# The skip term of a fused Mamba layer moved from TensorE to ScalarE, and three small edits at the stage ends

## The chip, the cores and the metric

The kernel runs on one core of a Trainium2 chip. The metric is the device time of one execution in microseconds (us); the verdict goes by medians of several runs. A core has five engines, each of which runs its own instructions in the order in which they stand: TensorE (PE; its weight loads are PEld in the profile), VectorE (DVE), ScalarE (ACT), GpSimd (POOL) and SyncE (SP), which issues most of the transfers (DMA). Engines wait for one another on semaphores only.

## What is computed

Four graph layers, each behind a layer norm and added to the 5000 x 128 node features. The change touches the first three:

```python
h = relu(layernorm(x));  x = x + L0(h)        # masked by labels: adj * (y @ y.T), rows normalised, 0.9 * sums + 0.1 * h0
h = relu(layernorm(x));  x = x + mamba(h)     # the second layer, below
h = relu(layernorm(x));  x = x + L2(h)        # hyperbolic: norms, artanh, tanh, then adj @ x_tangent
...
h = layernorm(relu(adj @ h @ gcn_w + gcn_b)) * ln_g + ln_b
xc, z = split(h @ w_in);  u = silu(conv4(xc) + conv_b)      # 256 channels each
dbc = u @ w_xp
dt = softplus(dbc[:, :8] @ w_dt + b_dt);  B = dbc[:, 8:24];  C = dbc[:, 24:]
hst[t] = exp(dt[t] * A) * hst[t-1] + dt[t] * B[t] * u[t]    # 16 states per channel, over all nodes in turn
ys[t] = hst[t] @ C[t]
y = (ys + u * D_skip) * silu(z);   out = y @ w_out
```

The adjacency is 5000 x 5000 in fp32 with entries 0 and 1. The skip term is `u * D_skip`, one factor for each of the 256 channels.

## The kernel before

**Stages.** Setup and first layer norm (to 46 us of the span), the masked layer (`aggregate_masked`, to 467), the fused second layer (`mamba`, to 1163), the hyperbolic chain (to 1193), its sums over neighbours (to 1372) and a tail. The nodes stand in 40 tiles of 128, in 10 blocks of 512. The masked layer reads the adjacency once and writes an 8-bit copy of it to DRAM (`adj_compact`), which the later layers read as `bits`.

**From the masked layer to mamba.** Sums over neighbours are matmuls of `h_halves` against the bits; `h_halves` holds each fp32 value as two fp16 halves, made by VectorE in five groups of eight tiles (`split`, a cast and a subtraction of 128 x 1024 elements each, L205 and L207). At the end of the masked layer GpSimd adds h0 and the sums to the features (L492, L495). A stage ends for all engines together; only then does mamba's SP fetch the first bits (`bits_load`, four DMAs for each block), and `layernorm_last` splits.

**mamba in chunks.** Ten chunks `c` of 512 nodes, 16 states `n` each, as two halves of 128 channels (unit `u` = 2n + h). For every unit ScalarE computes the decay exp(dt * A) (L1380) into one of three buffers, and VectorE scans 512 nodes (L1448). For every state GpSimd computes dt * B * u (`bx`, L1154, 128 x 1024), VectorE or GpSimd multiplies the states with C into `ps` (L1456, L1179), and TensorE adds `ps` up in the PSUM tile `y_bank`, nodes by channels, by eight fp32 transposes (`add_one`, L1603). The skip term goes into the same sums first: `skip_input` at n = 2 (L1595), eight matmuls of u with the diagonal matrix `diag_skip`, whose `start` clears the bank; the profile records them as 16. At the chunk's end VectorE multiplies with silu(z) (`gate`, L1463, into `yg`), and TensorE transposes `yg` back and multiplies by w_out in the next chunk.

**The front.** While chunk c runs, the inputs of chunk c + 1 are made on the same engines, at fixed places in their order: statistics on VectorE at n = 1, a root refined by GpSimd behind bx(6) (L1138), ScalarE's normalisation at u = 10 (L1236), TensorE's transposes, ScalarE's `h_t` at u = 13 (L1246), TensorE's convolution of each half at n = 5 and 6 (L1552), silu on ScalarE at u = 16 and 19 (with table loads), `project_u` (L1567) and the step size's logits (L1572) on TensorE, softplus in four ScalarE operations for each half (L1280 to L1286), and the step size on GpSimd. In chunks 0 to 7 TensorE also makes the sums over neighbours of block c + 2, 80 matmuls (L1626) strewn over the states by the table `FILL`. Block 0's sums and the front of chunk 0 come before the chunks with little beside them. Chunk 8 has a front but no sums, chunk 9 neither. ScalarE also gives back PSUM banks, saves states (L1371) and so on.

**Hyperbolic chain.** About 30 us of small VectorE operations, 128 x 40 each, with ScalarE in between. `artanh` takes two logs from ScalarE and a series of nine VectorE operations on the same input.

## Time and profile before

| what | value |
|---|---|
| median of 3 runs (lowest, highest) | 1390.66 us (1390.34, 1390.69) |
| profiled execution: time, span | 1391.41 us, 1389.3 us |
| mean granted TensorE clock | 0.927 of full speed |
| busy in the span | PE 1091.0 (79%), DVE 1061.9 (76%), ACT 831.5 (60%), POOL 629.7 (45%) |
| mamba, steady chunk, gate to gate | 61.42 us |

The profile is that of one execution. A timeline lists operations in order with start and duration; in brackets stands the idle time of the engine ahead of an operation and what released it. Operations of one line that follow each other at once are put into one row with their count. Line numbers are those of the kernel before.

### The profile page before, as it was taken

The page shows a single profiled execution, that of the slowest core. Times are in us where ns is not written, and L with a number is a line of the kernel's source. Part 1 is how long each engine was busy: PE and PEld are TensorE (multiplying, and loading weights), DVE is VectorE, ACT ScalarE, POOL GpSimd, SP SyncE. Part 2 cuts the span into 40 slices and gives each one's busy share as a digit, 9 for nine tenths or more (in the row PEclk, how much of TensorE's full clock was granted, in tenths as well). Part 3 has the DMA queues.
Part 4 walks back from the last instruction along what each step waited for, and adds up shares of the span by engine and source line. Part 5 has one row for each costly group of instructions (what it writes and reads, how often), then busy time and mean ns, then how long its engine had stood idle before and what let it go on. Part 6 is the DMA issues. An engine that isn't in the chain of part 4 may idle for free. (4 is left out here: it accounts for less than half of the span.)

```text
span 1389.3 us, 21821 instructions
## 1 busy us (share of the span) xinstructions
PE 1091.0 (79%) x7014; PEld 727.3 (52%) x7064; DVE 1061.9 (76%) x1399; ACT 831.5 (60%) x1583; POOL 629.7 (45%) x428
## 2 busy tenths in 40 slices
PE   0466677666677688999999999999978572699995
PEld 0233444333443334565665666566655562588884
DVE  7888898888898506999998989899897974633333
ACT  2766677666677135766776777676776632533333
POOL 3012112112112108998988989898897940000000
PEclk9998998998998899999999999999997785799998
DMA  9588898888897316435353443525322204255551
GB/s 277 212 308 313 338 341 307 307 321 312 336 338 266 129 51 227 131 107 173 96 169 114 147 134 111 173 78 175 106 78 93 76 16 161 61 165 164 166 166 35
DMA packets 66931, 252.84 MB, mean 182 GB/s; under 512 B 8392, under 2 KB 9168, under 8 KB 54032
## 3 DMA queue, kind: packets, MB, share of 16 engines
q1 hardware_dynamic: 49584, 220.56, 46.8%
q10 hardware_dynamic: 17280, 31.46, 6.0%
q8 instruction: 33, 0.54, 0.2%
q14 instruction: 34, 0.28, 0.1%
HBM read 219.88 MB, written 32.11 MB: 181 GB/s over the span
## 5 line engine op out<-in xcount | busy, mean ns | idle before, releaser
L1448 DVE TENSOR_TENSOR_SCAN agg<-ps,state_fast,bx_fast 128x512 f32<-128x512 f32 x320 | 391.5, 1266 | 73.9 <-ACT ps L1380 37.2
L1154 POOL TENSOR_TENSOR bx_fast<-dtu_fast,bbc_fast 128x1024 f32<-128x1024 f32 x160 | 374.0, 2367 | 24.2 <-DVE agg L1448 11.9
L1380 ACT ACTIVATE ps<-dts_fast,decay_fast 128x512 f32<-128x512 f32 x320 | 217.9, 686 | 104.1 <-DVE agg L1448 96.9
L400 DVE TENSOR_TENSOR masked<-bits,ps 128x1024 bf16<-128x1024 fp8e4 x200 | 235.6, 1218 | 24.1 <-DVE bits L391 20.4
L438 PE MATMUL ps<-h_halves,masked 128*128 128x257 f16 x1600 | 232.1, 292 | 11.0 <-DVE masked L400 10.3
L357 ACT ACTIVATE sign_out<-adj 128x2048 bf16<-128x2048 uint32 x100 | 190.2, 1902 | 37.3 <-DVE bits L391 30.3
L777 PE MATMUL ps<-h_halves,bits_l 128*128 128x257 f16 x1600 | 178.7, 275 | 33.5 <-DVE h_halves L668 33.5
L426 PE MATMUL ps<-y_block,yt 16*128 16x512 bf16 x400 | 82.5, 417 | 154.6 <-DVE masked L400 90.3
L1626 PE MATMUL ps<-bits_fast,h_halves 128*128 128x512 fp8e4 x800 | 194.3, 385 | 11.3 <-DMA bits_fast<-adj_compact 10.8
L438 PEld LDWEIGHTS ps<-h_halves,masked 128*128 128x128 bf16 x1600 | 148.3, 103 | 87.1 <-issue 42.7
L777 PEld LDWEIGHTS ps<-h_halves,bits_l 128*128 128x128 fp8e4 x1600 | 156.8, 98 | 55.4 <-DVE h_halves L668 33.8
L1603 PE MATMUL ps<-ident,ps_fast 128*128 128x128 f32 x1280 | 168.0, 282 | 8.5 <-DVE ps_fast L1456 6.9
L1603 PEld LDWEIGHTS ps<-ident,ps_fast 128*128 128x128 f32 x1280 | 154.3, 146 | 19.7 <-issue 6.9
L1456 DVE TENSOR_TENSOR ps_fast<-agg,ps 128x1024 f32<-128x1024 f32 x120 | 144.0, 1200 | 14.7 <-remote 10.5
L1626 PEld LDWEIGHTS ps<-bits_fast,h_halves 128*128 128x128 f16 x800 | 77.0, 99 | 110.0 <-issue 39.1
L391 DVE TENSOR_SCALAR bits<-adj 128x2048 fp8e4<-128x2048 f32 x100 | 128.6, 1286 | 4.3 <-issue 3.9
L426 PEld LDWEIGHTS ps<-y_block,yt 16*128 16x128 bf16 x400 | 19.2, 92 | 205.8 <-DVE masked L400 126.3
L1179 POOL TENSOR_TENSOR ps_fast<-agg,cbc_fast 128x1024 f32<-128x1024 f32 x40 | 94.8, 2369 | 0.0
L1552 PE MATMUL ps<-h_t_fast,conv_w_fast 128*128 128x512 f32 x160 | 73.1, 599 | 8.8 <-ACT h_t_fast L1246 7.9
L488 POOL TENSOR_TENSOR agg<-agg,l_r 128x512 f32 (+1 forms) x10 | 10.4, 1041 | 140.3 <-DVE l_r L414 140.3
L485 POOL TENSOR_SCALAR h_block<-h_block 128x512 f32<-128x512 f32 x10 | 16.4, 1641 | 118.2 <-DMA h_block<-in_L_gnn_h 118.2
L806 DVE TENSOR_TENSOR tail_s_blk<-ps,low_l 128x256 f32<-128x256 f32 x20 | 8.2, 420 | 80.7 <-ACT low_l L793 80.7
(289 smaller groups left out, 1246.6 us busy)
## 6 DMA issues: line engine op xcount, KB each, us to landing
adj<-in_adj SPq DMA_DIRECT2D x100, 1024.0 KB, 6.8
bbc_fast<-b_rows SPq DMA_DIRECT2D x80, 512.0 KB, 4.4
adj_compact<-bits ACTq DMA_DIRECT2D x100, 256.0 KB, 5.3
bits_fast<-adj_compact SPq DMA_DIRECT2D x40, 640.0 KB, 4.5
bits_l<-adj_compact SPq DMA_DIRECT2D x40, 640.0 KB, 4.0
cbc_fast<-b_rows SPq DMA_DIRECT2D x40, 256.0 KB, 4.8
x_cur<-in_x SPq DMA_DIRECT2D x5, 512.0 KB, 5.8
h_block<-in_L_gnn_h SPq DMA_DIRECT2D x10, 256.0 KB, 5.2
```

What stands on the lines that cost most here:

```text
L357: act.activation(junk[:, k % 2, :], adj[:, k % RING, :].bitcast(U32), ACT.Sign, accum_out=m.nz[:, bass.ds(ib * NCH + k, 1)]).then_inc(coun ...
L391: dve.tensor_scalar(bits[:, r, :], adj[:, r, :], 1.0, None, ALU.is_equal, saturate=False).then_inc(bits_ready, 1)
L400: dve.tensor_tensor(masked[:, q % 4, :, :], bits[:, r, j * 2 * W:(j + 1) * 2 * W].rearrange("p (s n) -> p s n", s=2), m.acc[2 + q % 2][:, ...
L426: mm = pe.matmul(m.acc[2 + q % 2][:, s, :], y16[rows, (2 * q + s) * P:(2 * q + s + 1) * P], yb[rows, :], start=True, stop=True)
L438: mm = pe.matmul(m.acc[it // 2][:, it % 2, 0:HW], masked[:, q % 4, s, it * P:(it + 1) * P], m.hh[:, 2 * q + s, 0:HW], start=(q + s == 0), ...
L777: mm = pe.matmul(m.acc[2 * par + it // 2][:, it % 2, 0:HW], bits[:, k, j * W + it * P:j * W + (it + 1) * P], m.hh[:, k * QT + j, 0:HW], st ...
L1154: pool.tensor_tensor(bx[:, n % LAG, :, :], dtu[:, :, :], bbc[:, n // 2 % 4, n % 2, :].unsqueeze(1).to_broadcast([P, 2, W]), ALU.mult).then ...
L1380: act.activation(da[u % 3], dts[:, q, h, :], ACT.Exp, scale=decay[:, h * ST + n:h * ST + n + 1]).then_inc(a_ready, 1)
L1448: dve.tensor_tensor_scan(hs[:, n % LAG, h, :], da[u % 3], bx[:, n % LAG, h, :], state[:, u:u + 1], ALU.mult, ALU.add).then_inc(scan_done, 1)
L1456: dve.tensor_tensor(ps[:, n % LAG, :, :], hs[:, n % LAG, :, :], c_bank.unsqueeze(1).to_broadcast([P, 2, W]), ALU.mult).then_inc(p_ready, 1)
L1603: mm = pe.matmul(y_bank[:, h, t * P:(t + 1) * P], ps[:, n % LAG, h, t * P:(t + 1) * P], m.ident[:, :], start=False, stop=(n == ST - 1 and ...
L1626: mm = pe.matmul(agg_bank, m.hh[:, j, half * D:(half + 1) * D], bits[:, k, jq * W:(jq + 1) * W], start=(e == 0), stop=(e == 2 * T - 1), sk ...
```

## The change

- **Skip term.** `skip_terms` on ScalarE at u = 12 writes u * D_skip into `yg` (two Copy operations with a factor for each partition); `skip_input` stands at n = 9 and adds `yg` to the sums by eight fp32 transposes. The wait for the gate of the chunk before, and the `start` that clears the bank, go to the first `add_one`. `diag_skip` and its making in setup go.
- **End of the masked layer.** SP fetches block 0's bits after the last load of h0, into a buffer that mamba now shares (`agg_bits`), and VectorE splits the first two of the five groups (`EARLY` = 2) in the masked stage's last step, once their sums' readers are done.
- **Chunk 0's front.** silu, the last log of softplus, the step size and the first bx work on halves of 128 x 512; the first decay is issued early; the first two scans wait for the halves.
- **Tables.** Block 1's sums, which run beside the front of chunk 0, have a table of their own (`FIRST_FILL`).
- **Hyperbolic chain.** The series of `artanh` is issued ahead of the wait for ScalarE's logs, at two places.

```diff
+        dve.sem_inc(high_ready, EARLY)
+        dve.sem_inc(halves_ready, EARLY)
...
-        split(0)
+        split(EARLY)
...
-        for g in range(1, T // GT):
+        for g in range(EARLY + 1, T // GT):
...
+                sp.wait_ge(bits_out[k], 16 * (NCH // RING + 1))
+            for k in range(4):
+                sp.dma_start(first_bits[:, k, :].bitcast(BF16),
+                             m.adj8[0, :, k * QT * W // 2:(k + 1) * QT * W // 2]).then_inc(first_bits_in[k], 16)
...
+                        last = act.activation(m.agg[:, bass.ds(ib * BT + (t - BT), 1), :].rearrange("p a d -> p (a d)"), at(t), ACT.Relu,
+                                              scale=n_rstd[:, t:t + 1], bias=n_shift[:, t:t + 1])
+                    last.then_inc(n_done, 1)
...
+            dve.wait_ge(n_done, NB - 1)
+            dve.wait_ge(masked_used, NB * NPAIR + 4)
+            for g in range(EARLY):
+                at = slice(g * GT, (g + 1) * GT)
+                dve.tensor_copy(m.hh[:, at, 0:D], m.agg[:, at, :]).then_inc(split_step, 1)
+                dve.wait_ge(split_step, 2 * g + 1)
+                dve.tensor_tensor(m.hh[:, at, D:2 * D], m.agg[:, at, :], m.hh[:, at, 0:D], ALU.subtract).then_inc(split_step, 1)
+            dve.wait_ge(split_step, 2 * EARLY)
...
+        def artanh_series(n):
...
+        artanh_series(norm[:, OF_X])
         dve.wait_ge(for_dve, 6)
         artanh(norm[:, OF_X], S("at_x"))
...
+            for k in range(4):
+                bits_load(1, k)
...
+            def first_step_size():
+
+                for h in range(2):
+                    pool.wait_ge(first_ln, h + 1)
+                    pool.tensor_tensor(dts[:, 0, h, :], dts[:, 0, h, :], soft[:, h, :], ALU.add).then_inc(first_dt, 1)
+                    pool.wait_ge(first_dt, 2 * h + 1)
+                    pool.tensor_tensor(dtu[:, h, :], dts[:, 0, h, :], us[:, 0, h, :], ALU.mult).then_inc(first_dt, 1)
+                pool.wait_ge(first_dt, 4)
+                pool.sem_inc(dt_ready, 2)
+                pool.wait_ge(bbc_in[0], 16)
+                for h in range(2):
+                    pool.tensor_tensor(bx[:, 0, h, :], dtu[:, h, :], bbc[:, 0, 0, :], ALU.mult).then_inc(first_dt, 1)
+                pool.wait_ge(first_dt, 6)
+                pool.sem_inc(bx_ready, 1)
+
...
-                if h == 1:
+                if isinstance(f, int) and f == 0:
+                    act.wait_ge(soft_step, 2 * h + 2)
+                    act.activation(soft[:, h, :], soft[:, h, :], ACT.Ln, bias=1.0).then_inc(first_ln, 1)
+                    if h == 1:
+                        act.wait_ge(first_ln, 2)
+                        act.sem_inc(soft_step, 1)
+                elif h == 1:
                     act.wait_ge(soft_step, 5 * f + 4)
...
+            def skip_terms(c, q):
+
+                act.wait_ge(u_ready, c + 1)
+                for h in range(2):
+                    act.activation(yg[:, h, :], us[:, q, h, :], ACT.Copy, scale=skip[:, h:h + 1]).then_inc(skip_ready, 1)
...
+                        if u:
+                            decay_of(c, q, u)
+                    else:
+                        if u == 0:
+                            act.wait_ge(dt_ready, 2 * c + 1)
                         act.wait_ge(scan_done, c * UN + (u - 2 if u >= 3 else (-1, 0, -2)[u]))
-                    act.activation(da[u % 3], dts[:, q, h, :], ACT.Exp,
-                                   scale=decay[:, h * ST + n:h * ST + n + 1]).then_inc(a_ready, 1)
+                        decay_of(c, q, u)
                     front_last(c, q, u)
                     if h == 1 and n >= 2:
                         save_state(c, n - 2)
...
+                    if u == 12:
+                        skip_terms(c, q)
...
             for u in range(UN):
+                if u == 30:
+                    act.wait_ge(first_dt, 1)
+                    decay_of(0, 0, 0)
...
-                dve.wait_ge(bx_ready, c * ST + (n + 1))
+                if not (isinstance(c, int) and c == 0 and n == 0):
...
+                    if isinstance(c, int) and c == 0 and n == 0:
+                        dve.wait_ge(first_dt, 5 + h)
...
             def skip_input(c, q):
 
-                if not (isinstance(c, int) and c == 0):
+                pe.wait_ge(skip_ready, 2 * c + 2)
+                for h in range(2):
+                    for t in range(BT):
+                        pe.matmul(y_bank[:, h, t * P:(t + 1) * P], yg[:, h, t * P:(t + 1) * P], m.ident[:, :],
+                                  start=False, stop=False, is_transpose=True, skip_group_check=True)
+
+            def add_one(c, n):
+
+                multiplied(pe, c, n)
+                if n == ADD_ORDER[0] and not (isinstance(c, int) and c == 0):
                     pe.wait_ge(gated, c)
                 for h in range(2):
                     for t in range(BT):
-                        pe.matmul(y_bank[:, h, t * P:(t + 1) * P], us[:, q, h, t * P:(t + 1) * P], diag_skip[:, h, :],
-                                  start=(t == 0), stop=False, skip_group_check=True)
-
-            def add_one(c, n):
-
-                multiplied(pe, c, n)
-                for h in range(2):
-                    for t in range(BT):
                         mm = pe.matmul(y_bank[:, h, t * P:(t + 1) * P], ps[:, n % LAG, h, t * P:(t + 1) * P], m.ident[:, :],
-                                       start=False, stop=(n == ST - 1 and t == BT - 1), is_transpose=True, skip_group_check=True)
+                                       start=(n == ADD_ORDER[0] and t == 0), stop=(n == ST - 1 and t == BT - 1), is_transpose=True, skip_group_check=True)
...
             FILL = (2, 18, 8, 4, 0, 0, 0, 6, 2, 4, 8, 4, 12, 8, 4, 0)
 
+            FIRST_FILL = (2, 18, 8, 4, 0, 4, 0, 6, 12, 4, 8, 4, 4, 4, 2, 0)
...
                         transpose_y(c - 1, n - 2)
-                    if n == 2:
+                    if n == 9:
                         skip_input(c, q)
```

The silu halves of chunk 0 (u = 16 and 19) are `first_half_silu` and `second_half_silu`, one ScalarE operation of 128 x 512 each. Around the skip term, in a chunk that runs in the steady state, ScalarE's order before, from the normalisation to `h_t`:

```order
L1236 ACTIVATE by_node_fast<-by_node_fast,shift_fast,rstd_fast 128x128 x4
L1380 ACTIVATE ps<-dts_fast,decay_fast 128x512
L1371 ACTIVATE state_fast<-agg 128x2
L1331 ACTIVATE y_t_fast<-ps 128x512
L1380 ACTIVATE ps<-dts_fast,decay_fast 128x512 x2
L1371 ACTIVATE state_fast<-agg 128x2
L1243 ACTIVATE h_t_fast<-h_t_fast 128x3
L1246 ACTIVATE h_t_fast<-ps,ln_b_fast,ln_g_fast 128x512
```

And ScalarE's order now, at the same place (the same operations at other line numbers):

```order
L1273 ACTIVATE by_node_fast<-by_node_fast,shift_fast,rstd_fast 128x128 x4
L1444 ACTIVATE ps<-dts_fast,decay_fast 128x512
L1434 ACTIVATE state_fast<-agg 128x2
L1394 ACTIVATE y_t_fast<-ps 128x512
L1444 ACTIVATE ps<-dts_fast,decay_fast 128x512
L1440 ACTIVATE yg_fast<-us_fast,skip_fast 128x512 x2
L1444 ACTIVATE ps<-dts_fast,decay_fast 128x512
L1434 ACTIVATE state_fast<-agg 128x2
L1280 ACTIVATE h_t_fast<-h_t_fast 128x3
L1283 ACTIVATE h_t_fast<-ps,ln_b_fast,ln_g_fast 128x512
```

The two scaled copies (L1440) stand between two decays, ahead of `h_t`, the operation for which the convolution waits. On TensorE, before, the skip matmuls stood between a transpose of `yg` (n = 2) and the sums of a later block:

```order
L1626 MATMUL ps<-bits_fast,h_halves 128x512 x18
L1545 MATMUL ps<-ident,yg_fast 128x128 x4
L1595 MATMUL ps<-diag_skip_fast,us_fast 128x128 x8
L1626 MATMUL ps<-bits_fast,h_halves 128x512 x8
L1587 MATMUL ps<-c_parts_fast,pick_fast 128x512
```

TensorE's order now, further on in the chunk (n = 8 to 10), where the transposes of the scaled copies stand:

```order
L1645 MATMUL ps<-w_in_fast,h_t_fast 128x128 x4
L1713 MATMUL ps<-agg_bits,h_halves 128x512 x2
L1673 MATMUL ps<-c_parts_fast,pick_fast 128x512
L1680 MATMUL ps<-ident,yg_fast 128x128 x8
L1690 MATMUL ps<-ident,ps_fast 128x128 x8
L1653 MATMUL ps<-us_fast,w_cbr_fast 40x512 x2
```

The eight transposes (L1680) come in ahead of `project_u` (L1653), behind the convolution and the second part of h @ w_in. VectorE's order at the end of the masked stage, before:

```order
L414 TENSOR_SCALAR l_r<-l_r 128x4
L384 REGISTER_ALU
L384 COMPARE_AND_BRANCH
L262 UNCONDITIONAL_BRANCH
L1433 UNCONDITIONAL_BRANCH
L210 BN_STATS stats_l<-x_cur 128x6 x4
```

And now, where the branches L264 and L1516 are again the change of stage:

```order
L423 TENSOR_SCALAR l_r<-l_r 128x4
L393 REGISTER_ALU
L393 COMPARE_AND_BRANCH
L429 CAST h_halves<-agg 128x8x128
L431 TENSOR_TENSOR h_halves<-agg,h_halves 128x8x128
L429 CAST h_halves<-agg 128x8x128
L431 TENSOR_TENSOR h_halves<-agg,h_halves 128x8x128
L264 UNCONDITIONAL_BRANCH
L1516 UNCONDITIONAL_BRANCH
L212 BN_STATS stats_l<-x_cur 128x6 x4
```

Two casts and two subtractions now stand ahead of the change of stage, beside GpSimd's last additions.

## Rows read from the trace of the kernel before

**Rows 1.** VectorE in time over one chunk: start, duration (us), operation, [idle before, releaser].
```profile
715.09 1.22 DVE L1463 TENSOR_TENSOR yg_fast<-ps,zs_fast 128x1024 f32<-128x1024 f32 x1
...
761.69 1.28 DVE L1448 TENSOR_TENSOR_SCAN agg<-ps,state_fast,bx_fast 128x512 f32<-128x512 f32 x1 [1.18 <-ACT ps L1380]
...
776.51 1.22 DVE L1463 TENSOR_TENSOR yg_fast<-ps,zs_fast 128x1024 f32<-128x1024 f32 x1
```

**Rows 2.** ScalarE in time, same chunk and columns.
```profile
724.73 1.65 ACT L1236 ACTIVATE by_node_fast<-by_node_fast,shift_fast,rstd_fast 128x128 f32<-128x128 f32 x4 [0.36 <-POOL shift_fast L1138]
...
727.68 1.30 ACT L1380 ACTIVATE ps<-dts_fast,decay_fast 128x512 f32<-128x512 f32 x2
...
729.24 0.78 ACT L1246 ACTIVATE h_t_fast<-ps,ln_b_fast,ln_g_fast 128x512 f32<-128x512 f32 x1
...
758.10 0.69 ACT L1280 ACTIVATE soft_fast<-ps,b_dt_fast 128x512 f32<-128x512 f32 x1 [1.98 <-PE ps L1572]
```

**Rows 3.** TensorE in time, same chunk and columns.
```profile
720.34 1.95 PE L1595 MATMUL ps<-diag_skip_fast,us_fast 128*128 128x128 f32 x16
...
730.07 3.70 PE L1552 MATMUL ps<-h_t_fast,conv_w_fast 128*128 128x512 f32 x8 [0.88 <-ACT h_t_fast L1246]
...
745.60 1.04 PE L1603 MATMUL ps<-ident,ps_fast 128*128 128x128 f32 x8
746.56 1.91 PE L1567 MATMUL ps<-us_fast,w_cbr_fast 128*40 128x512 f32 x4
...
756.94 1.12 PE L1572 MATMUL ps<-bc_fast,w_dt_fast 8*128 8x512 f32 x2
```

**Rows 4.** TensorE in time, in chunk 0 and in chunk 8.
```profile
570.36 1.04 PE L1603 MATMUL ps<-ident,ps_fast 128*128 128x128 f32 x8 [0.54 <-DVE ps_fast L1456]
...
1059.73 1.87 PE L1683 MATMUL ps<-l_w_dot_fast,g_t_fast 128*128 128x1 f32 x8 [2.13 <-ACT dts_fast L1281]
```

**Rows 5.** Windows: length, busy us (xcount) of PE, PEld, DVE, ACT, POOL; PEclk, DMA share, GB/s.
```profile
715.00:776.00 61.00, 58.48 (x341) 38.18 (x345) 55.61 (x63) 43.69 (x90) 54.24 (x32) 1.00 0.41 135
1056.00:1076.00 20.00, 15.99 (x55) 10.98 (x55) 12.84 (x16) 9.67 (x19) 12.19 (x7) 0.55 0.43 145
```

**Rows 6.** VectorE, GpSimd and TensorE in time, around the masked stage's end.
```profile
421.04 1.94 DVE L391 TENSOR_SCALAR bits<-adj 128x2048 fp8e4<-128x2048 f32 x1 [0.43 <-issue]
...
462.50 0.17 DVE L414 TENSOR_SCALAR l_r<-l_r 128x4 f32<-128x4 f32 x1
467.06 0.87 DVE L210 BATCH_NORM_STATS2 stats_l<-x_cur 128x6 f32<-128x128 f32 x4 [4.38 <-PEq L262]
...
471.18 0.69 DVE L205 CAST h_halves<-agg 128x1024 f16<-128x1024 f32 x1
471.90 1.22 DVE L207 TENSOR_TENSOR h_halves<-agg,h_halves 128x1024 f16<-128x1024 f32 x1
...
421.86 2.24 POOL L492 TENSOR_TENSOR x_cur<-x_cur,h_block 128x512 f32 x1
...
463.92 1.26 POOL L492 TENSOR_TENSOR x_cur<-x_cur,h_block 128x512 f32 x1
465.34 1.26 POOL L495 TENSOR_TENSOR x_cur<-x_cur,agg  x1 [0.15 <-POOL x_cur L492]
...
471.53 18.85 PE L1626 MATMUL ps<-bits_fast,h_halves 128*128 128x512 fp8e4 x80 [10.80 <-DMA bits_fast<-adj_compact]
```

**Rows 7.** Front of chunk 0 in time, on TensorE, ScalarE, GpSimd and VectorE.
```profile
513.96 1.91 PE L1567 MATMUL ps<-us_fast,w_cbr_fast 128*40 128x512 f32 x4 [2.44 <-ACT zs_fast L1254]
...
522.63 1.06 ACT L1286 ACTIVATE soft_fast<-soft_fast 128x1024 f32<-128x1024 f32 x1
...
528.68 16.20 POOL L1154 TENSOR_TENSOR bx_fast<-dtu_fast,bbc_fast 128x1024 f32<-128x1024 f32 x7
...
531.07 4.81 DVE L1448 TENSOR_TENSOR_SCAN agg<-ps,state_fast,bx_fast 128x512 f32<-128x512 f32 x4 [36.65 <-POOL bx_fast L1154]
```

**Rows 8.** VectorE in time, in the hyperbolic chain.
```profile
1169.48 0.20 DVE L577 TENSOR_TENSOR hc_at_x<-hc_lp,hc_lm 128x40 f32<-128x40 f32 x1 [0.47 <-ACT hc_lm L544]
```

More of the change, by code:

```diff
@@ L597, in artanh @@
             stt(S("poly"), S("poly"), 1.0, n, ALU.add, ALU.mult)
+        def artanh(n, out):
+            tt(out, S("lp"), S("lm"), ALU.subtract)
             stt(S("poly"), out, -0.5, S("poly"), ALU.mult, ALU.add)
@@ L957, in mamba @@
         if fused:
-            bits = sb("bits", [P, 4, KQ], FP8)
             hs = m.agg[:, 0:LAG * 2 * BT, :].rearrange("p (r h t) d -> p r h (t d)", r=LAG, h=2)
@@ L1069, in bits_load @@
                     return
-                if not (isinstance(g, int) and g == 0):
-                    sp.wait_ge(bits_used, g * 4 + (k - 3))
+                sp.wait_ge(bits_used, g * 4 + (k - 3))
                 src = m.adj8[g, :, :] if isinstance(g, int) else m.adj8[bass.ds(g, 1), :, :].rearrange("b p n -> (b p) n")
@@ L1098, in body @@
                         bits_load(c + 3, 3)
-            for g in range(2):
-                for k in range(4):
-                    bits_load(g, k)
+            for k in range(4):
+                bits_load(1, k)
             b_store(0, 0)
@@ L1262, in silus @@
                 act.activation(us[:, q, :, :], us[:, q, :, :], ACT.Silu).then_inc(u_ready, 1)
-                if not (isinstance(f, int) and f == 0):
-                    silu_z(f - 1, 1 - q)
+                silu_z(f - 1, 1 - q)
                 act.preload_act_table_set("natural_log_exp_and_others")
@@ L1310, in front_step @@
                     take_h_t(f)
+                first = isinstance(f, int) and f == 0
                 if u == 16:
                     take_u(f, q, 0)
+                    if first:
+                        first_half_silu()
                 if u == 19:
                     take_u(f, q, 1)
-                    silus(f, q)
+                    if first:
+                        second_half_silu()
+                    else:
+                        silus(f, q)
                 if u == 20:
                     take_z(f, q, 0)
+                    if first:
+                        act.preload_act_table_set("natural_log_exp_and_others")
                 if u == 23:
@@ L1440, in scans @@
             def scans(c, n):
-                dve.wait_ge(bx_ready, c * ST + (n + 1))
+                if not (isinstance(c, int) and c == 0 and n == 0):
+                    dve.wait_ge(bx_ready, c * ST + (n + 1))
                 if not (isinstance(c, int) and c == 0 and n < LAG):
@@ L1640, in _ @@
             FILL = (2, 18, 8, 4, 0, 0, 0, 6, 2, 4, 8, 4, 12, 8, 4, 0)
+            FIRST_FILL = (2, 18, 8, 4, 0, 4, 0, 6, 12, 4, 8, 4, 4, 4, 2, 0)
             def fill(g, n):
                 if fused:
-                    if FILL[n]:
-                        aggregate(g, sum(FILL[:n]), FILL[n])
+                    table = FIRST_FILL if isinstance(g, int) and g == 1 else FILL
+                    if table[n]:
+                        aggregate(g, sum(table[:n]), table[n])
                 elif n == 12:
```

58 lines of the change are left out of this document (36 added, 22 removed).

## The prediction

> **What bounds the kernel now.** I read the page first for shares and stages, then windows over the second layer, where most of the edits lie, then one steady chunk engine by engine in time, then the waits at the two stage ends that the change touches.
>
> In a steady chunk no engine is full: of 61.00 us TensorE is busy 58.48, VectorE 55.61, GpSimd 54.24, ScalarE 43.69, at a granted clock of 1.00, 2.4 GHz [rows 5]. A loop through four engines sets the period, 776.51 − 715.09 = 61.42 us from gate to gate [rows 1]. Followed round: ScalarE's normalisation starts at 724.73, having waited 0.36 for GpSimd's refined root. From there to the end of `h_t` (729.24 + 0.78 = 730.02) its operations stand back to back [rows 2]. The first convolution starts at 730.07, after TensorE idled 0.88 for `h_t`; from there TensorE has no wait up to the second logits, which end at 756.94 + 1.12 = 758.06 [rows 3]. ScalarE, idle 1.98 for them, starts the softplus at 758.10 [rows 2]; the decays stand behind it, and VectorE's scan at 761.69 waits 1.18 for one [rows 1]. VectorE's scans release bx, and bx(6) stands ahead of GpSimd's refinement: the loop closes. So what TensorE does before the convolution has 0.88 of slack already, and anything put on ScalarE between normalisation and `h_t`, or on TensorE between convolution and logits, is paid in full.
>
> **The skip term, removed.** The 16 recorded skip matmuls at n = 2 took 1.95 [rows 3]. They lie in the part that ends by waiting for `h_t`: their 1.95 makes that wait longer, 0.88 to about 2.8, and gains nothing. Their two constants in setup are made beside a longer job of GpSimd: nothing.
>
> **The skip term, added on ScalarE.** Two scaled copies of 128 x 512 stand ahead of `h_t`, behind the normalisation. The nearest row is a pair of decays, also with a factor for each partition: 1.30 [rows 2], pipelined start to start about 1.25. No wait lies between normalisation and `h_t` to absorb them, so 1.25 per chunk, bounds 1.0 and 1.3 (a copy might be shorter than an exponential). The 0.88 of idle time is TensorE's, not ScalarE's, and waits for just this.
>
> **The skip term, added on TensorE.** Eight fp32 transposes at n = 9, the form of the sums' row: 1.04, next start 0.96 later (745.60 to 746.56) [rows 3]. They stand ahead of `project_u`, in the stretch without waits: 0.9 per chunk, bounds 0.85 and 1.0. Their own wait, for the copies, is over by then: copies end near 729, the transposes run near 747. Behind them are queued the sums, `project_u`, and so logits and softplus.
>
> Together 2.15 in each of chunks 1 to 7: 7 x 2.15 = +15.0 (13.3 to 16.1). In chunk 0 TensorE has idle time in the same stretch (0.54 at 570.36 [rows 4]) and ScalarE some 0.2, so 2.15 − 0.74 = +1.4 (1.0 to 1.6). In chunk 8 TensorE itself waits for ScalarE behind the convolution (2.13 at 1059.73 [rows 4]), so its 0.9 is covered and only ScalarE's +1.25 counts (1.0 to 1.4). Chunk 9 has no front: nothing. The moved wait for the gate and the moved bank clear stand where the gate is long past: nothing; were the gate late, they would hold the first sums, and with them VectorE, which reuses the buffers.
>
> **The masked stage's end.** TensorE's first sums start at 471.53, after waiting 10.80 for the bits [rows 6]. With the bits fetched before (some 25 us earlier) the next to be late is the stage switch: GpSimd's last operation ends at 465.34 + 1.26 = 466.60, VectorE starts the next stage at 467.06 [rows 6]. So a start at 467.1, a gain of 4.4 at most. VectorE's two splits, 2 x (0.69 + 1.22) = 3.8 [rows 6], are free from 462.67, when its last row scale ends, and lie beside GpSimd's last additions. That neighbourhood has a price: at 421 a VectorE cast took 1.94 while GpSimd's addition took 2.24, against 1.26 for the same addition at 463.92 [rows 6]. With both casts excluding the additions, 2 x 0.7 = 1.4: −3.0. If subtractions exclude them too, all of it is serial: start near 470.5, −1.0. I take −3.0, range −4.4 to −1.0: the row shows a stretch with a cast and none with a subtraction. The Trainium skill, "SBUF — State Buffer", section "Who interferes with whom", holds that a VectorE operation with two SBUF inputs, or a cast, and a GpSimd operation that reads SBUF exclude each other, the second waiting until the first is through. By it the subtractions count as well, this term is −1.0 and the sum 2.0 higher; the row at 421 agrees for the cast, and no row here shows a subtraction beside GpSimd. Groups 3 to 5 are split in the next stage, ahead of their use: TensorE needs 18.85 / 5 = 3.8 us for each group [rows 6].
>
> **Chunk 0's front.** The first scan, at 531.07, waited 36.65 for the first bx [rows 7]. Before it lie the logarithm (1.06 from 522.63, so to 523.69) and three GpSimd operations, of which bx(0) ends at 528.68 + 16.20 / 7 = 530.99: 7.3 from logarithm to bx [rows 7]. By halves, the first half's step size lies beside the second half's softplus; the last logarithm is a half of about 0.6 and ends some 0.5 sooner, near 523.2; behind it lie four half operations until bx(0) is whole, about 1.2 each (half of 2.31; a 128 x 512 addition took 1.26 [rows 6]), 4.8, and 0.2 between engines: 528.2, a gain of 2.8. `project_u` at 513.96 waits 2.44 for a z that stands behind silu and a table load [rows 7]; the earlier half silu shortens this, but ten more of block 1's sums fill the place (18.85 / 80 = 0.24 each [rows 6]), so I count 0.4 of it, not 2.4. I take −3.2, range −3.6 to −2.5.
>
> **Hyperbolic chain.** VectorE waits 0.47 for ScalarE's logs at 1169.48 [rows 8], and 0.48 at the second place. Nine series operations of about 0.2, moved ahead of the wait, hide both: −0.9 (−1.0 to −0.7).
>
> **Sum against the profiled execution.** −3.0 − 3.2 + 1.4 + 15.0 + 1.25 − 0.9 = +10.55: 1391.41 becomes 1401.96, and its span 1389.3 becomes 1399.9. That execution lies 0.75 above the median of the runs, 1390.66; in terms of the median, 1401.2. The bounds give +6.3 to +14.9: 1397.0 to 1405.6.
>
> **The rivals.**
>
> *The copies and transposes are hidden (faster).* It decides at the convolution's wait of 0.88: if `h_t` is not what holds the loop, the loss disappears and the small edits remain, −3.0 − 3.2 − 0.9 = −7.1: 1383.6 (1381.7 to 1386.5). For it: TensorE, the busiest engine, sheds 1.95 and takes on 0.96. Against it: the idle row before the convolution names `h_t`, and everything from there to the scan at 761.69 is back to back. Chance 0.13. This is the other side of my forecast.
>
> *Only one of the two lands.* If the stretch after the convolution has room that the rows don't show, ScalarE's share alone counts: 9 x 1.25 − 7.1 = +4.1, 1394.8. If ScalarE has room ahead of `h_t`, TensorE's share alone does: 8 x 0.9 − 7.1 = 0.1, 1390.8, no change. 0.06 and 0.07.
>
> *The clock falls.* In chunk 8, with waits like 2.13, the granted clock reads 0.55 over 20 us, against 1.00 in the steady chunk [rows 5], and eight small matmuls take 1.87 [rows 4]. The change lengthens the wait before the convolution from 0.88 to some 2.8. If the level drops to 1.2 GHz there, the convolution's 3.70 [rows 3] doubles: +3.7 for each fall. Four of seven chunks give +15, 1416; all seven 1427. Against it: all other gaps of the steady chunk are under 1 us, and one gap of 2 in 61 leaves TensorE over 90% busy. Chance 0.12. The Trainium skill, "TensorE: Matmul & The Clock Gate", section "HAM oscillation — how this bites in real kernels", says that a TensorE which keeps waiting between bursts falls to half rate, and that each burst then starts slow. The trace agrees in chunk 8 (0.55) and shows nothing of it in the steady chunks (1.00).
>
> **How the numbers follow.** Forecast 0.62; hidden 0.13; one share only 0.13, of which about half makes no change; clock 0.12. The likeliest case gives 1401.2. Slower cases hold 0.8, so the range leans up: from 1390.5, which takes in either share alone and leaves out the hidden case (0.13), to 1413.0, which takes in a clock that falls in up to three chunks and leaves out the worse half of that case (0.06). About 0.2% (1387.9 to 1393.4) is what a measurement of this kernel can tell from no change. Slower 0.62 + 0.06 + 0.12 = 0.80, within 0.07, faster 0.13.
>
> **What would show it.** Gate to gate in a steady chunk: 63.5 or 63.6 if I am right, 61.4 if hidden, 62.7 or 62.3 if one share lands, 66 or more if the clock falls, with a granted clock well below 1.00 in that window. The convolution's wait for `h_t` should read about 2 to 3 instead of 0.88, and the two copies 1.25 together, directly ahead of `h_t` but for one decay. The transposes at n = 9 should take about 1.0 with no wait of their own. The first sums should start near 468.5 with at most one stretched cast beside GpSimd (near 470.5 if subtractions are stretched too), and the first scan should come some 3 us sooner after them. The two waits for logs should be gone. The prediction is wrong if the period stays while the wait before the convolution grows: then something else, on VectorE or GpSimd, had set the loop.

## The result and the profile after

The changed kernel takes 1420.95 us (median, 1418.98 to 1422.13) against 1390.66: ratio 1.0214, 95% interval 1.0201 to 1.0227. The direction was as forecast, but the time lies 30 us above the kernel before, not 10.55, and outside the range. The profiled span is 1419.3 against 1389.3. From the marks in both traces (last row scale of the masked layer, first sums, first scan, the ten gates, the start and the first products of the hyperbolic chain):

| stretch | forecast, us | measured, us |
|---|---|---|
| to the last row scale of the masked layer | 0 | 464.54 − 462.50 = +2.0 |
| from there to mamba's first sums | −3.0 | 7.62 − 9.03 = −1.4 |
| front of chunk 0, to the first scan | −3.2 | 56.17 − 59.54 = −3.4 |
| chunk 0, first scan to gate | +1.4 | 67.63 − 63.56 = +4.1 |
| chunks 1 to 7 | +15.0 | +3.4, +2.0 and five times +3.7: +23.7 |
| chunk 8 | +1.25 | 65.26 − 65.08 = +0.2 |
| chunk 9 | 0 | 56.97 − 53.94 = +3.0 |
| last gate to the hyperbolic chain | 0 | 24.36 − 22.27 = +2.1 |
| hyperbolic chain | −0.9 | 21.88 − 22.78 = −0.9 |
| the rest | 0 | +0.5 |

A steady chunk of the changed kernel on VectorE, in time (start, duration, operation, idle before it with its releaser):

```profile
658.43 1.22 DVE L1549 TENSOR_TENSOR yg_fast<-ps,zs_fast 128x1024 f32<-128x1024 f32 x1
...
679.53 1.22 DVE L1542 TENSOR_TENSOR ps_fast<-agg,ps 128x1024 f32<-128x1024 f32 x1 [1.12 <-PE ps L1673]
...
721.85 1.22 DVE L1549 TENSOR_TENSOR yg_fast<-ps,zs_fast 128x1024 f32<-128x1024 f32 x1
...
744.63 1.22 DVE L1542 TENSOR_TENSOR ps_fast<-agg,ps 128x1024 f32<-128x1024 f32 x1 [2.81 <-PE ps L1673]
...
769.72 1.22 DVE L1542 TENSOR_TENSOR ps_fast<-agg,ps 128x1024 f32<-128x1024 f32 x1 [1.83 <-remote]
772.12 1.28 DVE L1534 TENSOR_TENSOR_SCAN agg<-ps,state_fast,bx_fast 128x512 f32<-128x512 f32 x1 [1.18 <-ACT ps L1444]
...
786.95 1.22 DVE L1549 TENSOR_TENSOR yg_fast<-ps,zs_fast 128x1024 f32<-128x1024 f32 x1
```

From gate to gate 65.10 us, in the chunk before it 63.42, against 61.42 [rows 1]. The wait at 761.69 of before is there again, unchanged at 1.18. What grew are two waits of VectorE's multiplication with C, which by the program waits for L1673, TensorE's spread of C over the partitions. One stands behind the convolution in TensorE's order: 2.81 at 744.63 (1.12 at 679.53), where no such wait stood before. The other is 1.83 at 769.72, which was 1.07; the trace lacks that matmul and names no releaser there. ScalarE and TensorE in the same chunk:

```profile
731.48 1.65 ACT L1273 ACTIVATE by_node_fast<-by_node_fast,shift_fast,rstd_fast 128x128 f32<-128x128 f32 x4 [0.35 <-POOL shift_fast L1159]
...
735.07 1.32 ACT L1440 ACTIVATE yg_fast<-us_fast,skip_fast 128x512 f32<-128x512 f32 x2
736.29 0.67 ACT L1444 ACTIVATE ps<-dts_fast,decay_fast 128x512 f32<-128x512 f32 x1
...
737.22 0.78 ACT L1283 ACTIVATE h_t_fast<-ps,ln_b_fast,ln_g_fast 128x512 f32<-128x512 f32 x1
```

The copies take 1.32 together, and h_t ends 738.00 − 731.48 = 6.52 us after the normalisation's start, where it was 730.02 − 724.73 = 5.29 [rows 2].

```profile
674.64 3.70 PE L1638 MATMUL ps<-h_t_fast,conv_w_fast 128*128 128x512 f32 x8 [2.11 <-ACT h_t_fast L1283]
...
730.42 0.66 PE L1631 MATMUL ps<-ident,yg_fast 128*128 128x128 f32 x4 [1.43 <-ACTq L1396]
...
734.42 0.66 PE L1624 MATMUL ps<-ident,by_node_fast 128*128 128x128 f32 x4 [0.35 <-ACTq L1396]
734.91 1.04 PE L1690 MATMUL ps<-ident,ps_fast 128*128 128x128 f32 x8
738.05 5.40 PE L1638 MATMUL ps<-h_t_fast,conv_w_fast 128*128 128x512 f32 x8 [2.10 <-ACT h_t_fast L1283]
...
755.27 1.04 PE L1680 MATMUL ps<-ident,yg_fast 128*128 128x128 f32 x8
756.14 1.04 PE L1690 MATMUL ps<-ident,ps_fast 128*128 128x128 f32 x8
757.11 1.91 PE L1653 MATMUL ps<-us_fast,w_cbr_fast 128*40 128x512 f32 x4
```

Here is the term that missed most. The convolution waits 2.10 for h_t instead of 0.88 [rows 3], and its eight matmuls then take 5.40 instead of 3.70. At 674.64, with a wait of 2.11, they take 3.70, and that is the chunk of 63.42. The time freed at n = 2 shows earlier, as the wait of 1.43 at 730.42. The granted clock, by windows over the two chunks and over the two convolutions (length, busy us with counts of PE, PEld, DVE, ACT, POOL, then PEclk, DMA share, GB/s):

```profile
659.00:721.80 62.80, 57.49 (x332) 37.20 (x337) 55.62 (x62) 44.45 (x92) 54.97 (x32) 1.00 0.39 132
674.60:678.50 3.90, 3.85 (x10) 1.77 (x11) 3.81 (x4) 2.11 (x5) 3.90 (x3) 1.00 0.39 153
722.00:787.00 65.00, 59.69 (x334) 38.02 (x338) 56.04 (x63) 44.97 (x93) 54.58 (x32) 0.97 0.39 127
738.00:743.50 5.50, 5.45 (x9) 2.26 (x10) 3.82 (x4) 2.02 (x5) 5.50 (x3) 0.69 0.32 96
```

The clock reads 1.00 over the first chunk and its convolution, 0.69 over the second convolution: for part of it TensorE runs at 1.2 GHz, and 65.10 − 63.42 = 1.68 us are lost. It fell in seven of the nine convolutions of the chunks. Now the end of the masked stage:

```profile
464.54 0.17 DVE L423 TENSOR_SCALAR l_r<-l_r 128x4 f32<-128x4 f32 x1
464.79 0.69 DVE L429 CAST h_halves<-agg 128x1024 f16<-128x1024 f32 x1
465.51 1.94 DVE L431 TENSOR_TENSOR h_halves<-agg,h_halves 128x1024 f16<-128x1024 f32 x1
467.38 1.75 DVE L429 CAST h_halves<-agg 128x1024 f16<-128x1024 f32 x1
469.16 2.17 DVE L431 TENSOR_TENSOR h_halves<-agg,h_halves 128x1024 f16<-128x1024 f32 x1
...
466.34 2.24 POOL L510 TENSOR_TENSOR x_cur<-x_cur,h_block 128x512 f32 x1
468.73 1.52 POOL L513 TENSOR_TENSOR x_cur<-x_cur,agg  x1 [0.15 <-POOL x_cur L510]
...
472.16 19.42 PE L1713 MATMUL ps<-agg_bits,h_halves 128*128 128x512 fp8e4 x80 [9.40 <-DVEq L210]
```

The bits are there, and the first sums wait for the stage switch (9.40, by DVEq). But both subtractions are stretched, to 1.94 and 2.17 from 1.22 [rows 6], the second cast to 1.75, and GpSimd's additions to 2.24 and 1.52 from 1.26. VectorE is done at 471.33, and so is the stage.

### The profile page after: what moved, and what is told of

Read it like the earlier page. It is cut to its first block and busy times, and to the rows that moved or that the text cites. A ratio compares the mean times of both kernels' runs of the same rounds, so it can differ in the third digit from the quotient of the medians.

```text
span 1419.3 us, 21704 instructions
## 1 busy us (share of the span) xinstructions
PE 1104.3 (78%) x6935; PEld 729.3 (51%) x6984; DVE 1064.8 (75%) x1397; ACT 843.8 (59%) x1605; POOL 630.5 (44%) x431
## 5 line engine op out<-in xcount | busy, mean ns | idle before, releaser
L456 PE MATMUL ps<-h_halves,masked 128*128 128x257 f16 x1600 | 235.9, 296 | 10.5 <-DVE masked L409 9.8
L1713 PE MATMUL ps<-agg_bits,h_halves 128*128 128x512 fp8e4 x800 | 193.7, 384 | 10.0 <-DVEq L210 9.4
L800 PEld LDWEIGHTS ps<-h_halves,bits_l 128*128 128x128 fp8e4 x1600 | 156.7, 98 | 54.4 <-DVE h_halves L691 32.9
L1690 PE MATMUL ps<-ident,ps_fast 128*128 128x128 f32 x1280 | 171.1, 285 | 5.2 <-DVE ps_fast L1542 3.9
L1690 PEld LDWEIGHTS ps<-ident,ps_fast 128*128 128x128 f32 x1280 | 157.2, 149 | 18.9 <-issue 6.9
L1713 PEld LDWEIGHTS ps<-agg_bits,h_halves 128*128 128x128 f16 x800 | 76.8, 99 | 108.4 <-issue 27.4
L1638 PE MATMUL ps<-h_t_fast,conv_w_fast 128*128 128x512 f32 x160 | 84.8, 679 | 19.0 <-ACT h_t_fast L1283 19.0
```

What stands on the lines that cost most here:

```text
L456: mm = pe.matmul(m.acc[it // 2][:, it % 2, 0:HW], masked[:, q % 4, s, it * P:(it + 1) * P], m.hh[:, 2 * q + s, 0:HW], start=(q + s == 0), ...
L800: mm = pe.matmul(m.acc[2 * par + it // 2][:, it % 2, 0:HW], bits[:, k, j * W + it * P:j * W + (it + 1) * P], m.hh[:, k * QT + j, 0:HW], st ...
L1690: mm = pe.matmul(y_bank[:, h, t * P:(t + 1) * P], ps[:, n % LAG, h, t * P:(t + 1) * P], m.ident[:, :], start=(n == ADD_ORDER[0] and t == 0 ...
L1713: mm = pe.matmul(agg_bank, m.hh[:, j, half * D:(half + 1) * D], bits[:, k, jq * W:(jq + 1) * W], start=(e == 0), stop=(e == 2 * T - 1), sk ...
```

## Experiments

Each is a kernel of its own, timed beside the kernel before; the ratio is to that.

**The edits at the stage ends alone.** The skip term is put back as it was:

```diff
-                    if n == 9:
+                    if n == 2:
                         skip_input(c, q)
...
-                    if u == 12:
-                        skip_terms(c, q)
```

> The changed kernel with the skip term of the kernel before (sixteen recorded matmuls with a diagonal at n = 2, no copies on ScalarE), so that only the edits at the stage ends remain. By the sum of the prediction these are worth -3.0 - 3.2 - 0.9 = -7.1: 1383.6. By the two traces the boundary gave 1.4, the front of chunk 0 3.4 and the hyperbolic chain 0.9: -5.7, 1385.0. Rival: the masked layer's 2.0 us more in the trace of the changed kernel come from the edits at its end; then -3.7, 1387.0, and VectorE's last row scale stands near 464.5 again instead of 462.5. Steady chunk 61.42 by all of them.

Measured: 1387.57 us, ratio 0.9967 (0.9942 to 0.9993). Every steady chunk takes 61.42 or 61.43. The edits that are left gain: 1.4 at the boundary; 59.54 − 56.10 = 3.4 to the first scan, of which chunk 0 gives back 1.1 (64.69 against 63.56 to the gate); 0.9 in the hyperbolic chain. The last row scale stands at 462.34, where it stood before, so the 2.0 us more in the masked layer come with the skip term's edit, which in that layer changes nothing.

**What lowers the clock, and what each share costs.** In the first run TensorE gets the sixteen skip matmuls back as mere work:

```diff
+                    if n == 2:
+                        hold_clock(c, q)
                     if n == 9:
                         skip_input(c, q)
```

> The changed kernel with sixteen recorded matmuls put back on TensorE at n = 2 as mere work (u times the identity, into the sums' bank, which the first add clears), so that TensorE is as busy ahead of the convolution as before. Theory: the granted clock falls because TensorE stands idle there (3.9 us in the 8 us ahead of the convolution, 2.1 of it directly ahead); with the work back the first convolution takes 3.70 again instead of 5.40, a steady chunk 63.4 instead of 65.1, and the time is about 1421 - 8 x 1.7 = 1407. Rival: the clock falls for what the change adds (the wait of 2.1 directly ahead of the convolution, which stays); then the chunk stays at 65.1 and the time at 1421, or above it.

Measured: 1417.68 us, 1.0169 (1.0100 to 1.0239). The theory falls: chunks of 65.10 remain. TensorE over such a chunk, and over its first convolution:

```profile
721.30:786.30 65.00, 61.26 (x350) 39.90 (x354) 56.05 (x63) 44.97 (x93) 54.57 (x32) 0.97 0.38 127
737.00:743.00 6.00, 5.51 (x10) 2.31 (x11) 4.27 (x4) 2.52 (x6) 6.00 (x3) 0.72 0.30 118
```

```profile
726.54 1.95 PE L1680 MATMUL ps<-ident,us_fast 128*128 128x128 f32 x16
...
734.35 1.04 PE L1698 MATMUL ps<-ident,ps_fast 128*128 128x128 f32 x8
737.49 5.40 PE L1638 MATMUL ps<-h_t_fast,conv_w_fast 128*128 128x512 f32 x8 [2.10 <-ACT h_t_fast L1283]
```

The work is there (L1680 at 726.54), TensorE is busy 61.26 of 65.00 us, and the clock falls all the same behind the wait of 2.10. That TensorE is busy over the chunk does not hold it. In the next two runs one of the two shares is moved out of the way:

```diff
-                    if u == 12:
+                    if u == 17:
                         skip_terms(c, q)
```

> The changed kernel with ScalarE's two scaled copies moved from u = 12 to u = 17, behind h_t, where ScalarE waited 1.6 us for VectorE. Theory: ScalarE's share of 1.25 per chunk goes, TensorE's share stays (62.2 to 62.4 at the full clock); what is freed at n = 2 still makes TensorE wait, 0.9 directly ahead of the convolution and about 2 earlier. If that alone lowers the clock, a chunk takes 63.9 to 64.1 and the kernel about 1408; if the clock holds, about 1392. Rival: the place of the copies doesn't matter, since h_t does not hold the loop: 65.1 and 1421.

Measured: 1393.17 us, 1.0005 (0.9979 to 1.0031), chunks of 62.17. The convolution waits 0.88 again, and the clock holds:

```profile
728.63 3.70 PE L1638 MATMUL ps<-h_t_fast,conv_w_fast 128*128 128x512 f32 x8 [0.88 <-ACT h_t_fast L1283]
```

The earlier wait that the freed time leaves at n = 2 stays in this kernel, so that wait alone does not lower the clock. TensorE's share is 62.17 − 61.42 = 0.75, and moving two small ScalarE operations past h_t takes 27.8 us off the kernel.

```diff
-                    if n == 9:
-                        skip_input(c, q)
...
+                    if n == ST - 1:
+                        skip_input(c, q)
```

> The changed kernel with TensorE's eight transposes of the scaled copies moved from n = 9 to the end of n = 15, behind the logits, where TensorE waits 0.88 for VectorE. Theory: TensorE's share of about 0.8 per chunk goes, ScalarE's 1.25 and the clock's 1.7 stay: 64.3 a chunk, about 1414. Rival: the transposes cost as much there, since TensorE has no room in the chunk: 65.1 and 1421.

Measured: 1412.92 us, 1.0123 (1.0047 to 1.0198). Chunks of 64.34, and one of 62.64 in which the clock held: 0.76 and 0.78 less than 65.10 and 63.42, TensorE's share again; 62.64 − 61.42 = 1.22 is ScalarE's. The three sizes add up: 1.22 + 0.75 + 1.68 = 3.65 of the 3.68 by which a chunk grew.

**The wait alone.** The old skip term, and the two copies beside it, read by nothing:

```diff
+                    if u == 12:
+                        copies_only(c, q)
```

> The run with the old skip term (1387.57, chunk 61.42) and, beside it, the two scaled copies on ScalarE at u = 12, whose result nothing reads. TensorE's work is that of the kernel before, word for word; only its wait ahead of the first convolution grows, from 0.88 to 2.1. Theory: this wait alone lowers the clock: a chunk 61.42 + 1.25 + 1.7 = 64.4, some 1387.6 + 8 x 2.95 = 1411. Rival: the clock needs the change of TensorE's work too; then 62.7 a chunk and 1398.

Measured: 1406.65 us, 1.0117 (1.0100 to 1.0134). TensorE's program is that of the first run here (the old skip term), in a steady chunk that of the kernel before. Two of its convolutions:

```profile
730.80 3.70 PE L1640 MATMUL ps<-h_t_fast,conv_w_fast 128*128 128x512 f32 x8 [2.10 <-ACT h_t_fast L1286]
...
793.44 5.40 PE L1640 MATMUL ps<-h_t_fast,conv_w_fast 128*128 128x512 f32 x8 [2.10 <-ACT h_t_fast L1286]
```

Both wait 2.10; the clock holds in the first and falls in the second. It fell in three of the nine, chunks taking 62.64 or 64.33. Without the copies, in the first run, the wait is 0.88 and none of the steady chunks falls. So the longer wait is enough, though not each time; with the work of the changed kernel around it, the clock fell in seven. What decides between the two was not found.

**Matmuls in the wait.** The changed kernel, with both shares where the change put them; eight matmuls of the sums move from n = 7 and 8 to n = 4, directly ahead of the convolution:

```diff
-FILL = (2, 18, 8, 4, 0, 0, 0, 6, 2, 4, 8, 4, 12, 8, 4, 0)
+FILL = (2, 18, 8, 4, 8, 0, 0, 0, 0, 4, 8, 4, 12, 8, 4, 0)
```

> The changed kernel as it is (copies at u = 12, transposes at n = 9), with eight matmuls of the sums over neighbours moved from n = 7 and 8 to n = 4, where they stand between the last sums and the first convolution, in its wait of 2.1 us. Theory: with work directly ahead of the convolution the clock holds: its eight matmuls take 3.70 again, a chunk 62.7 to 63.4 (ScalarE's share stays, up to 0.7 is won by the move), the kernel about 1404 to 1409. Rival: what lowers the clock lies further ahead or elsewhere; then 5.40 stays, 64.4 to 65.1 a chunk, 1416 to 1421.

Measured: 1395.72 us, 1.0042 (1.0026 to 1.0057), better than the theory gave. Its convolution, and the window of a chunk:

```profile
729.10 1.89 PE L1713 MATMUL ps<-agg_bits,h_halves 128*128 128x512 fp8e4 x8
731.36 3.70 PE L1638 MATMUL ps<-h_t_fast,conv_w_fast 128*128 128x512 f32 x8 [0.37 <-ACT h_t_fast L1283]
```

```profile
715.20:777.10 61.90, 58.92 (x339) 37.31 (x338) 55.99 (x63) 44.83 (x93) 54.61 (x32) 1.00 0.40 133
```

The eight matmuls end 0.37 ahead of the convolution, which takes 3.70 in every chunk, at a clock of 1.00; a chunk takes 61.93. One line of a table gives back 25 of the 30 us, but not all of that is the clock: the chunk in which the clock had held shrank too, from 63.42 to 61.94, as eight matmuls left the stretch behind the convolution. Over chunks 1 to 7 that is some 10 us, the six falls that are gone another 10, and chunk 9 gives 3. For the falls at the convolution this shows the cause: TensorE has no work directly ahead of it, and work there holds the clock.

**Both shares out of the way, and what the room is worth.** Copies at u = 17 and transposes last:

```diff
-                    if u == 12:
+                    if u == 17:
                         skip_terms(c, q)
...
+                    if n == ST - 1:
+                        skip_input(c, q)
```

> The changed kernel with the copies at u = 17 and the transposes at the end of n = 15. Theory: neither share lies on the loop and the clock holds: a chunk 61.42, about 1387.6, as with the old skip term, though TensorE does 1 us less work in each chunk. Rival: TensorE's transposes cost their 0.75 there too: 62.2 and 1393; or TensorE's saving counts after all: 60.4 and 1380.

Measured: 1390.62 us, 1.0001 (0.9991 to 1.0011); chunks of 61.42. That eight transposes of 1.04 stand for sixteen matmuls of 1.95 is worth nothing where it lies, as forecast. Two runs then move eight or twelve matmuls of the sums to n = 2, from n = 10, and from n = 9 too:

```diff
-FILL = (2, 18, 8, 4, 0, 0, 0, 6, 2, 4, 8, 4, 12, 8, 4, 0)
+FILL = (2, 18, 16, 4, 0, 0, 0, 6, 2, 4, 0, 4, 12, 8, 4, 0)
...
+FILL = (2, 18, 20, 4, 0, 0, 0, 6, 2, 0, 0, 4, 12, 8, 4, 0)
```

> As before, with both late, and the eight matmuls of the sums over neighbours that stood at n = 10, ahead of the second logits, at n = 2, where the skip matmuls stood. Theory: only work between convolution and logits counts, so 8 x 0.24 = 1.9 of it moved into the time freed shortens a chunk to 59.5, the kernel by 7 x 1.9 = 13 to about 1374; the convolution's wait reads 0.9 again. Rival: VectorE or GpSimd (busy 55.6 and 54.2 of 61.4) hold the loop once TensorE is out of the way: 60.5 to 61.4, 1381 to 1388.

> As the run before it, with the four matmuls of n = 9 at n = 2 as well. Theory: another 0.9 a chunk if there is room at n = 2 (58.6, 1368); none, and a later start of the convolution, if the room of 1.95 is used up by the eight (59.5 to 60.4, 1374 to 1380). Rival: no gain over both late, 1388.

Measured: 1416.04 us, 1.0182 (1.0165 to 1.0199), and 1420.08 us, 1.0205 (1.0165 to 1.0245): nearly as slow as the changed kernel, though all convolutions of the chunks take 3.70. TensorE between the two logits in the first of them, and the window there:

```profile
751.71 1.12 PE L1658 MATMUL ps<-bc_fast,w_dt_fast 8*128 8x512 f32 x2
754.51 1.87 PE L1773 MATMUL ps<-l_w_dot_fast,g_t_fast 128*128 128x1 f32 x8 [1.68 <-ACT dts_fast L1330]
756.24 1.84 PE L1773 MATMUL ps<-ones,g_sq_fast 128*128 128x1 f32 x8
757.95 3.58 PE L1690 MATMUL ps<-ident,ps_fast 128*128 128x128 f32 x16
761.45 1.12 PE L1658 MATMUL ps<-bc_fast,w_dt_fast 8*128 8x512 f32 x2
```

```profile
752.00:762.00 10.00, 8.32 (x36) 6.98 (x35) 7.57 (x7) 3.95 (x9) 6.11 (x4) 0.66 0.74 251
```

Without the eight matmuls TensorE waits 1.68 for ScalarE to empty a bank (L1330), the clock falls to 0.66, and sixteen transposes take 3.58 instead of 1.91 to 1.94. The sums there had covered a wait and held the clock. Taken from n = 7 and 8 instead, eight, or the six of n = 7 (this second kernel also has the unused tile of the next group):

```diff
-FILL = (2, 18, 8, 4, 0, 0, 0, 6, 2, 4, 8, 4, 12, 8, 4, 0)
+FILL = (2, 18, 16, 4, 0, 0, 0, 0, 0, 4, 8, 4, 12, 8, 4, 0)
...
+FILL = (2, 18, 14, 4, 0, 0, 0, 0, 2, 4, 8, 4, 12, 8, 4, 0)
```

> The run with both late, and eight matmuls of the sums over neighbours moved to n = 2, this time the six of n = 7 and the two of n = 8, so that the eight of n = 10 still cover TensorE's wait for the softplus. Theory: the sums between convolution and project_u are on the loop and cover nothing but what the transposes beside them also cover; project_u and the logits come 1.4 sooner, a chunk takes 60.0, seven chunks give 10, about 1381. Rival: without these sums TensorE waits for VectorE's add of the output or for ScalarE's copy of z, and the clock falls as in the run with the matmuls of n = 10 moved: 62 to 65 a chunk, 1395 or more.

> As the run before it, but only the six of n = 7 are moved (the two of n = 8 stay), and with the unused tile of the first run of this group. Theory: a chunk of 60.0 to 60.5 with the clock held, since the two still cover the copy of z: about 1382 to 1385, and 1.5 less if the tile matters. Rival: 61.4 a chunk or above, 1389 or more.

Measured: 1391.94 us, 1.0000 (0.9987 to 1.0013), and 1393.05 us, 1.0009 (0.9999 to 1.0018). Most chunks now take 60.7, which is 0.7 less and not the 1.4 of the theory, and in some the clock falls (62.4, 63.6), which eats it. In the chunk of 63.6 of the first run it falls between the two logits:

```profile
680.00:690.00 10.00, 9.41 (x49) 4.77 (x47) 8.84 (x15) 7.62 (x16) 9.44 (x5) 1.00 0.33 90
690.00:700.00 10.00, 10.00 (x46) 6.49 (x46) 5.76 (x6) 5.00 (x10) 5.11 (x4) 0.66 0.45 167
```

TensorE was busy 9.41 of the 10 us before, with no wait over 0.30, ending in small matmuls of one column and followed by transposes. So a wait is not the only thing behind which the clock fell; what did it here was not found.

**The masked layer.** Two runs with both shares late ask why it ends later. The first has an unused tile where the diagonal lay; the second makes the diagonal again, which nothing reads:

```diff
-        self.spread = sb("spread", 2 * ST, P)
+        self.spread, self.unused = sb("spread", 2 * ST, P), sb("unused", P, 2, P)
...
+        for h in range(2):
+            dve.tensor_scalar(self.diag_skip[:, h, :], m.ident[:, :], self.skip[:, h:h + 1], None,
+                              ALU.mult).then_inc(self.w_ready, 1)
```

> The run with both late (1390.62), with a tile of the size of the dropped diagonal (two columns of 128 fp32 in each partition) allocated in its place and used by nothing. In the profiles a block of the masked layer takes 41.46 or 41.47 us where the diagonal is there, 41.58 to 41.60 where it is not, and the layer ends 1 to 2 us later, though the change doesn't touch its loop. Theory: the place of the later tiles in memory makes this; then 41.46 a block again and about 1389. Rival: it comes from the two VectorE operations that are gone in setup, or from the place of the code; then 41.59 stays and 1390.6.

> The run with both late (1390.62), with the diagonal of the skip term allocated and made in setup as before (two VectorE operations), though nothing reads it. The unused tile alone left a block of the masked layer at 41.59. Theory: the two operations shift where VectorE stands when the masked layer starts, and with it the rhythm of its loop; then 41.46 a block, the layer's last row scale near 462.5 and about 1389. Rival: the place of the code, or its clock, makes the difference, and setup doesn't: 41.59 a block and 1390.6.

Measured: 1390.89 us, 0.9997 (0.9987 to 1.0007), the last row scale at 465.19; and 1388.30 us, 0.9979 (0.9968 to 0.9990), at 462.72:

```profile
12.16 0.50 DVE L944 TENSOR_SCALAR diag_skip_fast<-ident,skip_fast 128x128 f32<-128x128 f32 x2
...
462.72 0.17 DVE L423 TENSOR_SCALAR l_r<-l_r 128x4 f32<-128x4 f32 x1
```

In all kernels here in which setup makes the diagonal the mark lies at 462.1 to 462.7; in all others at 463.4 to 465.2. A block of the layer takes 41.46 to 41.49 or 41.58 to 41.61 us where nothing disturbs it. The tile's place isn't the cause; whether the two operations or the code that they shift is, stays open.

**A version that beats both.** Both shares late, the diagonal still made, and four matmuls moved from n = 7 to n = 2 (or to n = 3 and 4):

```diff
-FILL = (2, 18, 8, 4, 0, 0, 0, 6, 2, 4, 8, 4, 12, 8, 4, 0)
+FILL = (2, 18, 12, 4, 0, 0, 0, 2, 2, 4, 8, 4, 12, 8, 4, 0)
...
+FILL = (2, 18, 8, 5, 3, 0, 0, 2, 2, 4, 8, 4, 12, 8, 4, 0)
```

> Copies and transposes late, the diagonal still made in setup (1388.3), and only four matmuls of the sums moved, from n = 7 to n = 2. Theory: eight gave 0.7 a chunk, less than three matmuls' time, so four give it too, and leave TensorE the work that holds the clock at the logits: 60.7 a chunk, 7 x 0.7 = 5 less, 1383.5. Rival: the clock falls in some chunks as with eight (62.4 and 63.6 there): 1388 to 1391.

> As the run before it, with the four matmuls at n = 3 (one) and n = 4 (three), directly ahead of the convolution, in its wait of 0.88. Theory: the same gain, 1383.5, if the wait takes three of them (0.73) without making the convolution later. Rival: the convolution comes later by what doesn't fit, 61.0 to 61.4 a chunk, 1386 to 1388.

Measured: 1381.82 us, 0.9939 (0.9922 to 0.9956), and 1383.36 us, 0.9958 (0.9941 to 0.9974). Every steady chunk takes 60.70, at a clock of 1.00:

```profile
710.20:770.90 60.70, 58.96 (x339) 37.30 (x338) 55.90 (x64) 44.94 (x93) 54.60 (x32) 1.00 0.40 136
```

So the kernel is faster than before once the two shares stand off the loop and work that the loop had carried goes elsewhere. Whether this needs the change of the skip term is not shown: with the old skip term TensorE also waits 0.88 ahead of the convolution, about the time of four such matmuls, and no run moved them there.

## Why the prediction missed, point by point

- **The loop and the side of the result: right.** ScalarE's copies ahead of h_t and TensorE's transposes ahead of project_u are paid in each chunk, and the 1.95 saved at n = 2 is not gained. Sizes: 1.22 for 1.25, 0.75 for 0.9, together 2.0 for 2.15, shown by moving each alone. The wait ahead of the convolution came out at 2.10, not about 2.8, and for another reason than the forecast gave: with the skip matmuls gone and the copies late it is 0.88 again, and with the matmuls kept and the copies at u = 12 it is 2.10. The copies made it longer, the freed 1.95 did not. The way round the loop was only partly right too: ScalarE's share reaches VectorE by the spread of C behind the convolution (1.12 at 679.53), sooner than by logits and softplus.
- **The step that failed: the clock.** It stood among the rivals at 0.12, set aside because "one gap of 2 in 61 leaves TensorE over 90% busy". TensorE was 92% busy in such a chunk of the changed kernel (59.69 of 65.00 us) and 94% in the run with the work put back, and the clock fell in both. Busy share of a chunk was the wrong row to argue from; the right one was the stretch directly ahead of the convolution, which the change made longer. By the rival's price, 3.7 a fall, seven falls would have cost 26; they cost 1.68 each in the steady chunks, since the clock came back within the convolution (0.69 over it, not 0.50). The Trainium skill, "TensorE: Matmul & The Clock Gate", section "HAM oscillation — how this bites in real kernels", has bursts that start slow behind waits; the trace agrees in seven of the nine convolutions and not in the other two, which waited 2.11 and 1.77 and took 3.70. Chunk 0 (+4.1), chunk 1 (+3.4) and the five of +3.7 each hold such a fall. Together the falls are about 11 of the 19.4 us by which the sum missed; chunk 9 and what follows it are 5.1, the masked layer 2.0 and the boundary 1.6.
- **Chunk 9 and what follows it: put at nothing, measured +3.0 and +2.1.** TensorE's granted clock reads 0.71 over chunk 9 against 0.78 before, and the last gate and the output wait for it:

```profile
1112.60:1169.60 57.00, 39.67 (x223) 36.49 (x227) 48.64 (x51) 28.43 (x62) 38.87 (x19) 0.71 0.12 42
```

```profile
1169.56 1.23 DVE L1549 TENSOR_TENSOR yg_fast<-ps,zs_fast 128x1024 f32<-128x1024 f32 x1 [3.64 <-PE ps L1690]
1177.79 0.69 DVE L1554 TENSOR_TENSOR x_cur<-x_cur,ps 128x512 f32<-128x512 f32 x1 [7.01 <-PE ps L1699]
```

  The gate waits 3.64 (before 1.42), the output's add 7.01 (before 5.00). With either share late, chunk 9 takes 53.4 or 54.4. But with both shares where the change put them and matmuls in the wait of the chunks before, it takes 53.7 at a clock of 0.78, though chunk 9 itself is the same program there. So the two shares alone do not make the 3.0; what does stays open. Chunk 8 showed +0.2 where +1.25 was forecast; with the copies alone it showed 66.29 − 65.08 = +1.2, with the transposes alone 63.76, 1.3 less than before. What takes back the copies' cost there stays open.
- **The boundary: right in kind, mis-sized.** −1.4 for −3.0, inside its bounds. The subtractions count too: 1.94 and 2.17 for 1.22. Here the Trainium skill, "SBUF — State Buffer", section "Who interferes with whom", was the better guide than the row of the cast: by it the term was −1.0.
- **The front of chunk 0: mis-sized.** The first scan came 3.4 sooner, as forecast at 3.2, but chunk 0 gave 1.1 of it back: −2.3 net, below the range's end of −2.5.
- **The setup edit: put at nothing, cost about 1.5 to 2** in the masked layer. The cover of the two operations was named rightly; that a later stage would take longer without them was not foreseen.
- **The hyperbolic chain: right**, −0.9, both waits gone.
